# A graph kernel in two layers: block 7's record, store and four gathers in another order

### What does this kernel compute?

```python
h = relu(layernorm(x))                                   # layer 0
scores = where(adj > 0, h @ weight @ input.T, NEG_PAD)
x = x + softmax(scores / 0.07, axis=1) @ input
h = relu(layernorm(x)) @ W                               # layer 1
e = leaky_relu((h @ a_src)[:, None] + (h @ a_dst)[None, :], 0.2)
valid = (adj > 0) & (h.sum(axis=1) != 0)[None, :]
att = softmax(where(valid, e, NEG), axis=1), and 0 where not valid
att = where(att >= THR, att, 0) * valid.sum(axis=1)      # 0 where the row's top <= THR
x = x + elu(h + att @ h)
```

### Which lines change?

In step 11 (block b4 = 7, b3 = 8, b2 = 9, b1 = 10) ScalarE, VectorE and TensorE take block 7's pieces before those of other blocks, and ScalarE issues the store behind `hidden_x(b1)` in place of behind the next conversion. GpSimd gathers four more records of the second third before block 11's neighbours.

```diff
                 pool.wait_ge(folded, T * G)
-                records(1, Q, 2 * Q)
+                records(1, Q, 2 * Q + 4)
                 neighbours(NB - 1, 0, BG)
-                records(1, 2 * Q, T)
+                records(1, 2 * Q + 4, T)
...
+                    if b4 == last_of(1):
                         exponent(b3)
-                    more(1)
+                        more(1)
                         hidden(b4)
-                    more(2)
+                        more(1)
+                        keep_turned(b4)
                         exponent_of_edges(b3)
+                        more(1)
+                        keep_h(b4)
                         hidden_x(b1)
+                        store(b4)
                         keep_high(b2)
+                        more(1)
+                    else:
...
-                    more(5)
+                    more(6)
...
                     if 0 <= b1 < NB:
                         decode(b1)
+                    if b4 == last_of(1):
+                        record(b4)
                     if 0 <= b3 < NB:
                         shares(b3)
                     if 0 <= b1 < NB:
                         list_columns(b1)
-                    if 0 <= b4 < NB:
+                    if 0 <= b4 < NB and b4 != last_of(1):
                         record(b4)
...
+                    if b4 == last_of(1):
+                        turn_hid(b4)
                         edge_shares(b3)
-                    more(1)
-                    if 0 <= b2 < NB:
+                        more(1)
+                        project_hid(b4)
                         project_hx(b2)
-                    if 0 <= b4 < NB:
-                        turn_hid(b4)
-                    more(1)
-                    if 0 <= b4 < NB:
-                        project_hid(b4)
+                        more(1)
+                    else:
```

More of the change, by code:

```diff
@@ L988, in _ @@
                         continue
-                    if 0 <= b3 < NB:
+                    if b4 == last_of(1):
                         exponent(b3)
-                    more(1)
-                    if 0 <= b4 < NB:
+                        more(1)
                         hidden(b4)
-                    more(2)
-                    if 0 <= b3 < NB:
+                        more(1)
+                        keep_turned(b4)
                         exponent_of_edges(b3)
-                    if 0 <= b4 < NB:
-                        keep_turned(b4)
-                    more(1)
-                    if 0 <= b1 < NB:
+                        more(1)
+                        keep_h(b4)
                         hidden_x(b1)
-                    if 0 <= b4 < NB:
-                        keep_h(b4)
-                    if 0 <= b2 < NB:
+                        store(b4)
                         keep_high(b2)
-                    more(1)
-                    if n < NB and b4 == last_of(1):
-                        store(b4)
-                    more(5)
+                        more(1)
+                    else:
+                        if 0 <= b3 < NB:
+                            exponent(b3)
+                        more(1)
+                        if 0 <= b4 < NB:
+                            hidden(b4)
+                        more(2)
+                        if 0 <= b3 < NB:
+                            exponent_of_edges(b3)
+                        if 0 <= b4 < NB:
+                            keep_turned(b4)
+                        more(1)
+                        if 0 <= b1 < NB:
+                            hidden_x(b1)
+                        if 0 <= b4 < NB:
+                            keep_h(b4)
+                        if 0 <= b2 < NB:
+                            keep_high(b2)
+                    more(6)
                     if 0 <= b1 < NB:
@@ L1684, in _ @@
                         continue
-                    if 0 <= b3 < NB:
+                    if b4 == last_of(1):
+                        turn_hid(b4)
                         edge_shares(b3)
-                    more(1)
-                    if 0 <= b2 < NB:
+                        more(1)
+                        project_hid(b4)
                         project_hx(b2)
-                    if 0 <= b4 < NB:
-                        turn_hid(b4)
-                    more(1)
-                    if 0 <= b4 < NB:
-                        project_hid(b4)
+                        more(1)
+                    else:
+                        if 0 <= b3 < NB:
+                            edge_shares(b3)
+                        more(1)
+                        if 0 <= b2 < NB:
+                            project_hx(b2)
+                        if 0 <= b4 < NB:
+                            turn_hid(b4)
+                        more(1)
+                        if 0 <= b4 < NB:
+                            project_hid(b4)
                     more(2)
```

### Where does the old version spend its time?

The page is one execution under the profiler, slowest core; times in us unless marked ns, Lnnn a source line. Parts: engine busy times, 40 slices in busy tenths (PEclk is TensorE's granted clock), DMA queues, the critical chain, the costliest instruction groups (busy, mean ns, idle before and its releaser), DMA issues.

```text
span 627.4 us, 9941 instructions
## 1 busy us (share of the span) xinstructions
PE 412.0 (66%) x3079; PEld 273.4 (44%) x3079; DVE 462.9 (74%) x2116; ACT 418.8 (67%) x460; POOL 300.1 (48%) x337
## 2 busy tenths in 40 slices
PE   2457476767877777786859677686756371268873
PEld 0112143443645455463635345363636361157653
DVE  0095268797979898997969799797986835279992
ACT  3567779889988989899879798988322030025451
POOL 6000851333315060607757563365777777777500
PEclk9655677997987979799969889799685675579998
DMA  8999999999999999999999999995122223235531
GB/s 322 414 419 422 419 405 408 409 406 412 403 414 380 370 401 392 403 388 404 396 402 384 395 387 399 390 376 188 53 69 64 60 74 103 54 71 154 141 103 54
DMA packets 37768, 186.80 MB, mean 298 GB/s; under 512 B 7888, under 2 KB 8144, under 8 KB 18896
## 3 DMA queue, kind: packets, MB, share of 16 engines
q1 hardware_dynamic: 28352, 166.75, 67.5%
q0 software_dynamic: 9216, 19.11, 10.6%
q10 hardware_dynamic: 144, 0.27, 0.1%
HBM read 179.73 MB, written 6.37 MB: 297 GB/s over the span
## 4 chain that ended last, share of the span: by engine, by line
DVE 36%; DMA 20%; ACT 12%; PE 11%; POOL 10%; issue 8%; SPq 2%; DVEq 0%; ACTq 0%
DMA arena<-in_adj 19%; ACT arena L892 8%; POOL arena L834 7%; PE K L1538 3%; DVE keys L1081 3%; POOL arena L826 2%; ACT R_all L921 2%; PE K L1783 2%; DVE G L1191 2%; DVE RTp L1485 1%; DVE RTp L1250 1%; DVE stats L1297 1%; ACT hx L901 1%; DVE cand L1110 1%; DVE cand L1098 1%
## 5 line engine op out<-in xcount | busy, mean ns | idle before, releaser
L892 ACT ACTIVATE arena<-arena,half_c 128x2048 fp8e4<-128x2048 int32 x144 | 284.2, 1999 | 45.5 <-DMA arena<-in_adj 40.2
L826 POOL DMA_INDIRECT X<-in_L_gnn_input,idx_all x132 | 125.4, 950 | 167.9 <-DVE idx_near L1162 130.4
L1538 PE MATMUL K<-arena,bits 128*128 128x512 fp8e4 x576 | 170.3, 436 | 16.8 <-ACT arena L892 16.7
L834 POOL DMA_INDIRECT arena<-table,idx_near x96 | 92.7, 965 | 36.8 <-issue 28.6
L1538 PEld LDWEIGHTS K<-arena,bits 128*128 128x128 bf16 x576 | 59.7, 109 | 91.0 <-ACT arena L892 25.9
L1081 DVE MAX8 keys<-K 128x8 int32<-128x128 f32 x192 | 42.4, 281 | 40.4 <-PE K L1538 40.3
L834 POOL DMA_INDIRECT E<-table,idx_near x48 | 46.0, 959 | 28.9 <-DMA table<-hs 14.5
L1536 PE MATMUL K<-key_add,key_one 128*128 128x512 bf16 x48 | 20.7, 430 | 45.2 <-ACT arena L892 23.4
L850 POOL TENSOR_TENSOR E<-E 128x3072 f32<-128x3072 f32 (+3 forms) x4 | 12.9, 3223 | 51.1 <-DMA E<-in_L_gnn_input 50.9
L1631 PE MATMUL W<-X,RTp 128*128 128x128 f32 x240 | 35.2, 285 | 1.2 <-ACT hs L937 0.8
L1550 PE MATMUL G<-g,R_all 128*128 128x128 bf16 x324 | 25.0, 226 | 16.1 <-DVE g L1213 13.5
(11 more groups left out here) (281 smaller groups left out, 962.2 us busy)
## 6 DMA issues: line engine op xcount, KB each, us to landing
arena<-in_adj SPq DMA_DIRECT2D x144, 1024.0 KB, 11.3
hs<-table SPq DMA_DIRECT2D x12, 262.0 KB, 2.8
E<-in_L_gnn_input SPq DMA_DIRECT2D x3, 1024.0 KB, 15.0
out_x<-x_all SPq DMA_DIRECT2D x12, 256.0 KB, 3.1
table<-hs SPq DMA_DIRECT2D x11, 262.0 KB, 7.8
x_all<-in_x SPq DMA_DIRECT2D x1, 2560.0 KB, 13.8
X<-in_L_gnn_input,idx_all POOLq DMA_INDIRECT x132, 5.6
arena<-table,idx_near POOLq DMA_INDIRECT x96, 2.7
```

Source lines behind the costliest of these rows:

```text
L826: pool.indirect_dma_start(out=x_of(b)[:, e, :], out_offset=None, in_=inp, in_offset=bass.IndirectOffsetOnAxis(ap=idx_all[:, at:at + 1], ax ...
L834: pool.indirect_dma_start(out=E(g, t, 1)[:, 0, :], out_offset=None, in_=tables[g], in_offset=bass.IndirectOffsetOnAxis(ap=idx_near[:, t, g ...
L892: nc.scalar.activation(sign[:, load % SIGNS, :], ring[:, load % RING, :], ACT.Sign, bias=half_c[:], scale=1.0, saturate=False).then_inc(si ...
L1538: last = mm(bank_[:], bits[:, third * TB + j, :], sign[:, load % SIGNS, j * FOLD:(j + 1) * FOLD], start=False, stop=(third == G - 1 and j ...
```

### What were the times without the change?

| | before |
|---|---|
| median of 3 runs | 630.43 us |
| profiled execution | 629.07 us, its span 627.4 us |
| DVE busy | 462.9 us (74%) |
| ACT busy | 418.8 us (67%) |
| PE busy | 412.0 us (66%) |
| POOL busy | 300.1 us (48%) |
| chain that ended last | DVE 36%, DMA 20%, ACT 12%, PE 11%, POOL 10% |

### What was predicted before the run?

The prediction took GpSimd's queue of gathers as the bound, from block 7's store to the last stage's records. Gains of 2.4 + 0.4 = 2.8 us gave 630.43 - 2.8 = 627.7 us, 8 in 10 between 625.6 and 629.3.

### Faster or slower?

Run time stayed within half a per cent, down by 0.3%.

| | before | after |
|---|---|---|
| median of 19 runs each | 630.42 us | 628.6 us |
| ratio, 95% interval | | 0.997, 0.9957 to 0.9983 |
| profiled execution, its span | 629.07, 627.4 us | 630.09, 628.3 us |

The kernel is faster by 0.3%, about 1.9 us, with 1.1 to 2.7 us in the interval. The profiled execution of after took 630.09 us, above its median, and its span is longer than that of before; so the two traces are compared by stretches, not by spans.

What follows compares the result with a forecast made beforehand.

Steps and rivals of the forecast that it cites:

- The store goes out about 5 us earlier: Block 7's store: issued near 414.5 in place of 419.60, some 5 us earlier, with GpSimd starting near 423.
- Most of that is lost in a new wait for block 10's indices: GpSimd before block 10's neighbours: records end near 433, indices ready only at 435.54, so 2.4 of 5 us are kept.
- The four records ahead of block 11's neighbours keep the rest: GpSimd: four moved records (5.1 us) fill the short wait; neighbours start at 471.15, all behind them 2.8 us earlier.
- 0.4 was forecast: GpSimd before block 11's neighbours: filling the short wait for indices adds 0.4 us to the 2.4 us kept.
- Block 10's neighbours start at about 435.8: 2.4 of the 5 us are kept: GpSimd's gathers after eight records: start set by block 10's indices at 435.54, behind conversions waiting for loads nothing here speeds.
- The feared way to slower: Block 11's later neighbours delay its store; if the last third waited for it until 532, about 633 us; slower 0.06.
- The last stage followed the gathers: Final stage: VectorE waited 4.43 us for gathered records there, so the stage shifts with them.

### Why was the prediction right in direction and range, and where it missed?

The forecast was 627.7 us, 2.8 us below before; measured were 628.6 us, inside its range of 625.6 to 629.3, and by the ratio 1.9 us (1.1 to 2.7).

- **Main cause.** The kernel is faster because GpSimd's list of gathers, which sets when the last stage can start, loses idle time, by the two parts of the change together. Counted from the start of the step that completes the second third, the last third's gathers begin 1.7 and 2.4 us earlier in two traces of the changed kernel (118.33 and 117.61 us against 120.03), and the time fell by about 1.9 us. That this start sets the time was seen when TensorE alone was held back: the last third's gathers began 2.9 us later and the gain was gone. How the gain divides between the two parts is not settled, as said below.
- **The store goes out about 5 us earlier: right.** It was issued at 414.38 in place of 419.60, and GpSimd's second-third records began at 422.71 in place of 427.94.
- **Most of that is lost in a new wait for block 10's indices: right in kind.** GpSimd waited 4.97 and 3.61 us there in the two traces. This is why an issue that comes 5.2 us earlier gives less than 2 us.
- **The four records ahead of block 11's neighbours keep the rest: right.** With block 7's order changed but the four gathers left where they were, GpSimd waited 2.79 us for block 11's indices and the kernel took 1.0003 of the time before (0.9983 to 1.0022). With the four gathers alone it took 0.9981 (0.9958 to 1.0005), which does not tell 0.4 us from 1.9, so that these gathers alone carry most of the gain is not excluded. What the early store adds to them is seen in single traces: block 10's neighbours start at 27.67 and 26.84 us into the step, against 28.15 with the four gathers alone, and the last third's records at 118.33 and 117.61, against 118.67. From block 10's neighbours to the last third the changed kernel took 0.7 and 0.6 us less than before, where 0.4 was forecast; the wait that went accounts for 0.37, the rest are single gathers that took a little less time, which was luck and not forecast.
- **The step that failed: "Block 10's neighbours start at about 435.8: 2.4 of the 5 us are kept", with the indices taken as fixed at 435.54.** They started at 437.36, and 0.98 and 1.81 us were kept (27.67 and 26.84 us into the step against 28.65). The prediction looked at what the new order takes out from in front of block 7's pieces and not at what it puts behind them: the step's fourth load is now converted behind the store, its fold stands ahead of block 8's attention in TensorE's list, and block 10's first edges stand behind that. TensorE idled 3.54 us for the conversion (417.83), then ran its attention at a granted clock of 0.50, 4.0 us late. Most of that ended in waits that were there in any case: VectorE's idle time of 2.81 us ahead of block 10's columns, and the load that ScalarE waits for ahead of the cast that the indices need. In the first trace of the changed kernel 1.07 us came through, as that cast waited so long for TensorE; in the second it followed the load's conversion without a listed wait, and the indices were 0.57 us later than before all the same (26.57 against 26.00 us into the step). There the load itself came later: its conversion started at 19.95 us into the step against 19.54 before, and in all six traces of kernels with the early store it was 19.76 or later. Why it did is open; GpSimd's records, now gathered beside the last loads, may have taken part of the transfer rate. That the path through the attention is live was shown by holding the attention 3.4 us longer on TensorE alone: the cast waited 2.90 us for TensorE, the indices came 2.8 us later, GpSimd waited 7.10 us, and the kernel took 1.001 (0.999 to 1.0029), all of the gain lost.
- **How much the missed term cost in time is not settled.** With the fourth conversion put ahead of the store the attention was back at its old place and the kernel took 0.9961 (0.994 to 0.9983), with the attention put ahead of that fold 0.995 (0.9932 to 0.9967); both centres lie below the changed kernel's 0.997 and 0.9977, but all four intervals overlap. And neither trace had the indices earlier than the changed kernel's second trace (26.60 and 26.90 us into the step against 26.57).
- **The feared way to slower did not happen.** Block 11's store was issued at 523.2 in place of 520.2, since its neighbours started 3.8 us later, not 2.3. The reload that waits for it began at 525.5, and GpSimd came to the last third at 527.7 and did not wait. About 2 us of slack are left there.
- **The last stage followed the gathers: right.** VectorE's wait there was 4.41 us after and 4.43 before, 1.24 us earlier.

### What carries over to other kernels?

When one block's chain is moved forward, follow also what now stands behind it: on an engine that works in program order a displaced conversion can hold a fold, and through it work of a block that the change does not name. A wait further on can hide such a delay in one execution and let it through in the next, so take more than one trace. Look at the next wait of the engine that is released, as it caps the gain; here 5.2 us of earlier start became about 1.9, and without the useful gathers put in front of the wait after it nothing could be seen (1.0003). And for a gain of a few tenths of a per cent, count milestones from a common event near the change, since the spans of single traces moved by more than the change did (624.9 and 628.3 us for the same kernel).

### What did the runs show of the hardware?

- A wait of 3.54 us on TensorE cost more than its length: the granted clock was 0.50 in the window 417 to 422, in which it ended, the 1.2 GHz level, and six f32 matmuls of 128x128 took 1.49 us in place of 0.91. An idle time of 2.71 us at the same place in a second trace of the changed kernel was followed by 1.49 us too, and one of 2.04 us, with block 8's attention put ahead of the fourth load's fold, by 1.52 us.
- GpSimd's indirect transfers of 128 rows followed each other by 1.25 us (0.94 us busy, 0.30 us gap) in 113 cases of the trace before, others by 1.27 to 1.62 us: the eight records ahead of block 10's neighbours took 10.25 us. The page "DMA: Bandwidth & Descriptors" of the Trainium skill, in "SWDGE vs HWDGE vs iDMA", says that GpSimd computes the descriptors of its transfers in software; no run here shows whether that is what sets the 1.25 us.
- The same matmuls at the end of the kernel took 8.12 us in one trace of the changed kernel and 6.47 us in the other, at a granted clock of 0.83 and 1.00: 1.65 us, nearly as much as the change is worth.
